# Finished rows scattered straight to the output, a cast moved to ScalarE, and constant matmuls while TensorE waits

## The diff under test

A new last stage, and constant matmuls.

A scattered row now has 257 numbers: the normalised token, the token itself (x), and its index as a number; x and the normalised tokens lie in one tile `pay`. The scratch is filled from an input whose indices are outside the output. The blocks' normalised parts are loaded first, their x and indices behind them. b2 enters as one more matmul per block. VectorE adds the block's output to the x that came along, and GpSimd scatters each finished block to the output; rows of no token fall out by the bounds check. The second scratch, the eight gathers, the final store and the transposed mask are gone. The cast of the hidden layer goes from GpSimd to ScalarE, behind the block's gelu. `busy` multiplies the identity by itself into a bank that is free, 512 columns each, at nine places of TensorE's program.

```diff
+        pay = sb("pay", [P, T, ROWW])            # ROWW = 2 * D + 1
+        x = pay[:, :, D:2 * D]
+        def busy(pe, bank, n):
+            for _ in range(n):
+                pe.matmul(ps[:, bank, :], ident16[:], ident16[:].unsqueeze(1).to_broadcast([P, N // P, P]), start=True, stop=True)
...
             for it in groups():                  # attention_pe
+                if it == 0:
+                    pe.wait_ge(s_mt, 1)
+                    busy(pe, 2, 8)
...
+            busy(pe, 6, 3)
+            pe.wait_ge(s_x, 2)
+            busy(pe, 6, 4)
+            pe.wait_ge(s_mv, 2)
+            busy(pe, 6, 3)
             ln_pe(pe, 1)
+            busy(pe, 4, 3)
+            pe.wait_ge(s_xf, 4)
+            busy(pe, 4, 2)
...
+            busy(pe, 7, 3)                       # behind router_pe(pe, 0)
             pe.wait_ge(s_l0, 2)
...
             pe.wait_ge(s_fk, 3 * G)
+            busy(pe, 6, 4)
+            pe.wait_ge(s_yw, T)
+            busy(pe, 6, 9)
+            pe.wait_ge(s_mv, 3)
+            busy(pe, 6, 3)
             ln_pe(pe, 2)
             pe.wait_ge(dma["fcw"], 16)
             features_pe(pe)
+            busy(pe, 6, 2)
+            pe.wait_ge(s_x, 4)
+            busy(pe, 6, 4)
+            pe.wait_ge(s_mv, 4)
+            busy(pe, 6, 2)
+            pe.wait_ge(s_ly, 4)
+            busy(pe, 6, 2)
             ln_pe(pe, 3)
+            busy(pe, 4, 2)
             pe.wait_ge(dma["small"], 5 * 16)
             router_pe(pe, 1)
+            busy(pe, 4, 3)
+            pe.wait_ge(s_gm, 2)
+            busy(pe, 4, 4)
             pe.wait_ge(s_mk, 2)
...
-            for t in range(T):
-                pe.transpose(ps[0:E1, 6 + t // 4, ...], gt[:, MA, t, :], ident[:]).then_inc(s_mT, 1)
...
             y = ps[:, 2 + b % 2, 0:2 * D].rearrange("p (v n) -> p v n", v=2)      # block_output
+            pe.matmul(ps[:, 2 + b % 2, 0:2 * D], oh8[:, b:b + 1].to_broadcast([E1, P]),
+                      b2hl[:].rearrange("e v n -> e (v n)"), start=True, stop=False)
...
+            pe.wait_ge(s_sc[0], 16 * TB)
+            busy(pe, 0, 9)
+            pe.wait_ge(s_sc[1], 16 * TB)
+            busy(pe, 0, 6)
             pe.wait_ge(s_wl, 2 * E1)
...
-            for t in range(T):
-                last = pe.matmul(ps[:, 4 + t // 4, ...], maskT[:, t * P:(t + 1) * P], b2s[:], start=True, stop=True)
-            last.then_inc(s_b2, 1)
...
-                    dve.tensor_reduce(ys_rows[:, b - 2, :], y, AX.X, ALU.add).then_inc(s_ye, 1)
+                    link(dve.scalar_tensor_tensor(out=ys_rows[:, b - 2, :], in0=y[:, 0], scalar=th[:, 3:4],
+                                                  in1=xs_rows[:, b - 2, D:2 * D], op0=ALU.mult, op1=ALU.add))
+                    dve.scalar_tensor_tensor(out=ys_rows[:, b - 2, :], in0=y[:, 1], scalar=th[:, 3:4],
+                                             in1=ys_rows[:, b - 2, :], op0=ALU.mult, op1=ALU.add).then_inc(s_ye, 1)
...
-                cast(hT[:, b % 4, 0, :], h32[:, b % 4, :]).then_inc(s_h1h, 1)       # GpSimd
-            pool.wait_ge(s_ys, 64)
-            for t in range(T):
-                pool.indirect_dma_start(out=y_tok[:, t, :], out_offset=None, in_=ys_d, ...)
+            def scattered(b):
+                pool.wait_ge(s_ye, b + 1)
+                if b % 4 == 0:
+                    pool.wait_ge(s_ii, b // 4 + 1)
+                pool.indirect_dma_start(out=out_d, out_offset=bass.IndirectOffsetOnAxis(
+                    ap=ids_i[:, b:b + 1], axis=0), in_=ys_rows[:, b, :], in_offset=None, bounds_check=B * N - 1, oob_is_err=False)\
+                    .then_inc(s_fin, 16)
+            for b in range(NB):
+                scattered(b)
...
+                act.wait_ge(s_h1, HC1 * (b + 1))                                    # ScalarE
+                if b >= 4:
+                    act.wait_ge(s_y1, b - 3)
+                act.activation(hT[:, b % 4, 0, :], h32[:, b % 4, :], ACT.Copy).then_inc(s_h1h, 1)
```

More of the change, by code:

```diff
@@ L44 @@
 WS = 64.0
+ROWW = 2 * D + 1
 ROW = {}
@@ L53, with build @@
 ROWS = _at
-def build(nc, x_d, out_d, rows_d, ident_d, tri_d, ctx_d, wq_d, wk_d, wv_d, wo_d, cols_d, fmq_d,
+def build(nc, x_d, out_d, rows_d, ident_d, tri_d, ctx_d, wq_d, wk_d, wv_d, wo_d, cols_d, fmq_d, unused_d,
           wgate_d, wdown_d, wrouter_d, fcw_d, wr_d, w1_d, b1_d, w2_d, b2_d):
@@ L63, in sem @@
             return ctx.enter_context(nc.semaphore(name))
-        x = sb("x", [P, T, D])
+        pay = sb("pay", [P, T, ROWW])
+        x = pay[:, :, D:2 * D]
         rows = sb("rows", [P, ROWS])
@@ L82, in build @@
         wkm = stage[:, 4096:5120]
-        cols = sb("cols", [P, 4])
+        cols = sb("cols", [P, 6 + T])
         fbias = sb("fbias", [P, 2])
@@ L92, in build @@
         identb = sb("identb", [P, P], BF16)
-        big = sb("big", [P, 5 * 2048 + T * NH * P], F16)
+        big = sb("big", [P, 4 * 2048 + T * NH * P], F16)
         ctxT = sb("ctxT", [P, 2 * B, P])
@@ L110, in build @@
         qn = work[:, 6144:8192].rearrange("p (z h d) -> p z h d", z=2, h=NH)
-        qs = big[:, 5 * 2048:].rearrange("p (t h a d) -> p t h a d", t=T, h=NH, a=2)
+        qs = big[:, 4 * 2048:].rearrange("p (t h a d) -> p t h a d", t=T, h=NH, a=2)
         qT = sb("qT", [P, 3, G, N], F16)
@@ L121, in build @@
         o0 = work[:, 0:GT * 2 * N].rearrange("p (i a n) -> p i a n", i=GT, a=2)
-        norm = big[:, 8192:10240].bitcast(F32)
+        norm = big[:, 0:2048].bitcast(F32)
         s0T, s0R = norm[:, 0:N].rearrange("p (i r) -> p i r", r=R1), norm[:, N:2 * N]
@@ L137, in build @@
         maskb = sb("maskb", [P, T, 8], BF16)
-        maskT = work[0:E1, 5120:6144]
-        qs_flat = big[:, 5 * 2048:]
+        qs_flat = big[:, 4 * 2048:]
         wdf, wgf = stage[:, 0:2048], stage[:, 2048:2304]
@@ L155, in build @@
             .rearrange("p (b g n) -> p b g n", b=B, g=NG)
-        qT1 = big[:, 5 * 2048 + 8192:].bitcast(F32).rearrange("p (i n) -> p i n", i=GT)
+        qT1 = big[:, 4 * 2048 + 8192:].bitcast(F32).rearrange("p (i n) -> p i n", i=GT)
         e1 = (eh_flat.rearrange("p (j n) -> p j n", j=G + 1),
@@ L170, in build @@
         kT_flat = kT[:].rearrange("p w b h k -> p (w b h k)")
-        zeros = kT_flat[:, 0:2 * NB * P].bitcast(F32)
-        xs_rows = work[:, 0:NB * P].rearrange("p (b d) -> p b d", b=NB)
-        ys_rows = work[:, NB * P:2 * NB * P].rearrange("p (b d) -> p b d", b=NB)
+        xs_rows = work[:, 0:NB * ROWW].rearrange("p (b d) -> p b d", b=NB)
+        ys_rows = work[:, NB * ROWW:NB * (ROWW + D)].rearrange("p (b d) -> p b d", b=NB)
         xsT = kT_flat[:, 0:2 * NB * P].rearrange("p (v n) -> p v n", v=2)
@@ L177, in build @@
         h32 = stage[:, 1024:3072].rearrange("p (z n) -> p z n", z=4)
-        y_tok = stage[:, 0:1024].rearrange("p (t d) -> p t d", t=T)
+        ids_i = sb("ids_i", [P, NB], U32)
+        oh8 = sb("oh8", [E1, NB], F16)
+        b2hl = sb("b2hl", [E1, 2, D], F16)
         e8 = sb("e8", [P, 6, 8])
@@ L187, in build @@
         b1s = sb("b1s", [P, NB, HC1])
-        xs_d = nc.dram_tensor("sorted_tokens", (NB * P, D), F32, kind="Internal").ap()
-        ys_d = nc.dram_tensor("sorted_outputs", (NB * P, D), F32, kind="Internal").ap()
+        xs_d = nc.dram_tensor("sorted_tokens", (NB * P, ROWW), F32, kind="Internal").ap()
         ps = ctx.enter_context(nc.psum_tensor("ps", [P, 8, 512], F32))
@@ L233, in build @@
         s_sp = sem("maxima_tables_zeroed")
[L234 to L237, removed]
+        s_oh = sem("block_expert_rows")
+        s_b2 = sem("b2_split")
         s_zs = sem("scratch_zeroed")
@@ L241, in build @@
         s_b1 = sem("block_biases")
-        s_sc = sem("tokens_scattered")
+        s_sc = [sem(f"tokens_scattered{r}") for r in range(2)]
         s_xl = [sem(f"blocks_loaded{r}") for r in range(4)]
+        s_xr = [sem(f"block_residuals_loaded{r}") for r in range(4)]
+        s_id = sem("token_ids")
+        s_ii = sem("slot_ids")
         s_bt = sem("blocks_transposed")
@@ L247, in build @@
         s_ye = sem("block_outputs_out")
-        s_ys = sem("block_outputs_stored")
-        s_yg = [sem(f"outputs_gathered{r}") for r in range(2)]
         s_wh = sem("expert_weights_hi")
@@ L753, in ln_pe @@
                 pe.wait_ge(s_xn, T * k + t + 1)
-                pe.transpose(ps[:, 6 + t // 4, (t % 4) * P:(t % 4 + 1) * P], xn[:, t, :], ident[:]).then_inc(s_xt, 1)
+                pe.transpose(ps[:, 6 + t // 4, (t % 4) * P:(t % 4 + 1) * P], pay[:, t, 0:D] if k == 3 else xn[:, t, :],
+                             ident[:]).then_inc(s_xt, 1)
         def halves(ap):
@@ L838, in _ @@
                 sp.dma_start(dst, src).then_inc(dma["small"], 16)
-            sp.wait_ge(s_zr, 1)
-            sp.dma_start(xs_d.rearrange("(b p) d -> p b d", p=P), zeros.rearrange("p (b d) -> p b d", b=NB)).then_inc(s_zs, 16)
+            sp.dma_start(xs_d.rearrange("(b p) d -> p b d", p=P), unused_d.unsqueeze(1).to_broadcast([P, NB, ROWW]))\
+              .then_inc(s_zs, 16)
             sp.wait_ge(s_proj, 2 * len(PROJ))
```

(79 more changed lines are left out.)

## The program it belongs to

```python
def _L1_ffn_ref(x, Wr, br, W1, b1, W2, b2):          # x: the normalised tokens
    route_logits = jnp.einsum('bsd,de->bse', x, Wr) + br
    selected_expert = jnp.argmax(jax.nn.softmax(route_logits, axis=-1), axis=-1)
    out = jnp.zeros_like(x)
    for e in range(8):
        h = jax.nn.gelu(jnp.einsum('bsd,dh->bsh', x, W1[e]) + b1[e], approximate=False)   # 128 -> 512
        y = jnp.einsum('bsh,hd->bsd', h, W2[e]) + b2[e]
        out = jnp.where((selected_expert == e)[..., None], y, out)
    return out
...
x = x + jnp.tanh(g_xattn[0]) * _L0_xattn_ref(_layernorm(x), ctx_1024, ...)   # 16 heads of 64, softmax
x = x + jnp.tanh(g_ffn[0])   * _L0_ffn_ref(_layernorm(x), ...)               # 8 experts, top 2, capacity
x = x + jnp.tanh(g_xattn[1]) * _L1_xattn_ref(ctx_1024, ctx_1024, _layernorm(x), ...)
x = x + jnp.tanh(g_ffn[1])   * _L1_ffn_ref(_layernorm(x), ...)
return x
```

## Where the time went without the edit

| what | value |
|---|---|
| time, median of 3 | 407.11 us |
| profiled execution: its own time / span in the profile | 408.36 / 406.5 us |
| busy: PE / DVE / ACT / POOL | 317.6 / 245.0 / 174.8 / 172.9 us |
| mean granted TensorE clock | 0.849 |
| gathers of finished rows, L1287 | 8, 952 ns each on POOL |
| GpSimd's casts of the hidden layer, L1170 | 15, 618 ns each |
| VectorE's remainder L1146 / sum of halves L1151 | 691 / 418 ns each, 15 of each |

### Its profile

How to read it: one execution, slowest core, us unless ns; L and a number is a source line. 1 busy time by engine, 2 the same in 40 slices (tenths; PEclk the granted TensorE clock), 3 DMA queues, 4 the chain that set the end, 5 groups by cost and what they waited for, 6 DMA issues and landing times.

```text
span 406.5 us, 5775 instructions
## 1 busy us (share of the span) xinstructions
PE 317.6 (78%) x1960; PEld 165.1 (41%) x1960; DVE 245.0 (60%) x619; ACT 174.8 (43%) x343; POOL 172.9 (43%) x197
## 2 busy tenths in 40 slices
PE   1979979557989999994899469999999853079940
PEld 0334434334433345473464234333335442068730
DVE  5895885653777775346368945457666657136631
ACT  2355955726666664503629030245553311056600
POOL 6613853925557655794024420022321402513343
PEclk9996996756999999997689976699999965569965
DMA  8500000400000000002000000011122000131022
GB/s 251 183 1 0 2 0 1 168 0 2 1 2 2 3 0 2 2 28 78 0 2 0 0 0 3 1 52 54 55 70 88 1 0 8 51 93 27 27 65 84
DMA packets 14443, 14.30 MB, mean 35 GB/s; under 512 B 2760, under 2 KB 10960, under 8 KB 14288
## 3 DMA queue, kind: packets, MB, share of 16 engines
q1 hardware_dynamic: 13904, 12.90, 10.0%
q0 software_dynamic: 512, 1.05, 0.9%
HBM read 10.83 MB, written 3.01 MB: 34 GB/s over the span
## 4 chain that ended last, share of the span: by engine, by line
PE 54%; POOL 14%; DVE 13%; issue 8%; ACT 5%; DMA 4%; SPq 1%; POOLq 0%; ACTq 0%; DVEq 0%
PE ps L606 8%; PE ps L1544 6%; POOL el L534 6%; PE ps L1438 4%; PE ps L446 4%; PE ps L1587 3%; PE ps L1452 3%; PE ps L1599 2%; PE ps L615 2%; PE ps L624 2%; PE ps L594 2%; PE ps L640 2%; PE ps L635 2%; PE ps L645 2%; POOL sorted_tokens L1278 2%
## 5 line engine op out<-in xcount | busy, mean ns | idle before, releaser
L534 POOL TENSOR_TENSOR el<-e,eh 128x512 f16<-128x512 f32 x40 | 45.9, 1158 | 38.0 <-ACT eh L524 37.7
L720 DVE TENSOR_REDUCE qT<-ps 128x2 f32<-128x308 f32 x64 | 28.0, 472 | 30.8 <-PE ps L606 30.8
L1270 POOL TENSOR_TENSOR big<-stage,big 128x512 f16<-128x512 f32 x16 | 18.5, 1179 | 62.0 <-ACT big L1404 62.0
L521 ACT ACTIVATE e<-ps 128x512 f32<-128x512 f32 x40 | 24.0, 599 | 33.0 <-PE ps L391 26.4
L606 PE MATMUL ps<-kT,big 64*128 64x308 f32 x128 | 34.2, 527 | 1.8 <-DVE qT L720 1.8
L546 DVE TENSOR_REDUCE mx<-ps 128x2 f16<-128x308 f32 x64 | 27.8, 479 | 5.7 <-PE ps L377 4.7
L606 PEld LDWEIGHTS ps<-kT,big 64*128 64x128 f32 x128 | 15.4, 205 | 27.6 <-DVE qT L720 20.2
L1438 PE MATMUL ps<-stage,ctxT 128*128 128x512 f32 x48 | 24.7, 664 | 0.1
L377 PE MATMUL ps<-kT,qT 128*128 128x154 f16 x128 | 19.8, 263 | 5.9 <-DVE mx L546 3.3
L1544 PE MATMUL ps<-big,work 128*128 128x512 f16 x96 | 22.9, 400 | 1.7 <-DVE work L1051 1.7
L524 ACT ACTIVATE eh<-ps 128x512 f16<-128x512 f32 x40 | 23.9, 597 | 0.0
(11 more groups left out here) (249 smaller groups left out, 707.6 us busy)
## 6 DMA issues: line engine op xcount, KB each, us to landing
stage<-w_in SPq DMA_DIRECT2D x16, 256.0 KB, 2.9
stage<-wdown_in SPq DMA_DIRECT2D x1, 1024.0 KB, 4.8
sorted_tokens<-kT SPq DMA_DIRECT2D x1, 960.0 KB, 7.8
work<-sorted_tokens SPq DMA_DIRECT2D x3, 256.0 KB, 3.3
sorted_outputs<-work SPq DMA_DIRECT2D x3, 256.0 KB, 2.3
stage<-wk_in SPq DMA_DIRECT2D x1, 512.0 KB, 3.5
x<-x_in SPq DMA_DIRECT2D x1, 512.0 KB, 7.2
stage<-wv_in SPq DMA_DIRECT2D x1, 512.0 KB, 8.0
```

What stands on the lines that cost most here:

```text
L521: act.activation(e32[:, slot, :], ps[:, s_bank(i), :], ACT.Exp).then_inc(s_e, 1)
L534: pool.tensor_tensor(el[:, g % 2, slot, :], e32[:, slot, :], eh[:, g % 2, slot, :], ALU.subtract).then_inc(s_el, 1)
L720: dve.tensor_reduce(mx1[:, g % 2, t, 2 * u:2 * u + 2], ps[:, 6 + u, 0:2 * M].rearrange("p (j m) -> p j m", j=2), AX.X, ALU.max, negate=Tru ...
```

## Expected

The prediction took the last expert layer's end and TensorE at half clock after waits as the bounds. From 407 us it took 9 for the end and 10 for the constants, giving 388 us, between 380 and 397.

## Timing with the edit

The kernel now needs 2.6% less time.

The changed kernel takes 395.87 us (median of 4 runs, 395.02 to 396.66) against 407.48 before: a ratio of 0.974, 95% interval 0.969 to 0.979. The profiled execution has a span of 393.5 us, against 406.5. The forecast was 388, between 380 and 397.

The account below looks back on a forecast made before the run.

Parts of the forecast that it names:

- The end: End of the last expert layer: shorter tail, less the slower loop and wider rows, gains 9 us.
- 13.5 us off the tail: Behind the last hidden matmuls: 21.6 us of store, gathers and final sum shrink to some 8 us.
- gave 4.5 back: Last expert layer: 4 us lost in the block loop and perhaps 0.5 us to wider rows.
- 8 us of remaining work: Tail: the last block's gelu, cast, remainder, output matmuls, sums, scatter and its landing take some 8 us.
- the only limit: Block loop: ScalarE, with gelu and cast, becomes the limit at 1.9 us a block against TensorE's 1.63.
- The wider rows: Scatter and load of sorted tokens: rows of 1028 bytes instead of 512 cost perhaps 0.5 us.
- The constants: Stretches where TensorE limits at half clock after waiting: constant matmuls hold the clock up, 10 us likely.
- two thirds of 15 us: All stretches with constants: 15 us at most, 10 likely, since fillers have gaps and some obstruct real work.
- Feature attention: From 246 to 256 us with surroundings, clock 0.53: full clock would give back about 6 us.
- First gate: From 193 to 202 us, clock 0.68, with its neighbour to 206: full clock would give back about 5 us.
- Last norm and router: Last layer norm, router and first blocks: full clock would give back about 4 us.
- The other side: Clock stays low, constants delay nine places, blocks reach 3 us: loop loses 20 us, about 411; slower has chance 0.02.

## Review

### Why the direction was right and the size was not

The main cause of the 11.6 us is the new end of the last expert layer: with it alone, without a constant matmul, the kernel took 399.07 us, 8.4 us less than before. The constants gave another 3.2 us (399.07 to 395.87), and on the old kernel 2.2 us (407.45 to 405.29).

**The end: forecast 9 us, measured 8.4.** The forecast took 13.5 us off the tail, for the store, the eight gathers and the final sum, and gave 4.5 back. Behind the last hidden matmuls 21.6 us became 10.0, so the tail shrank by 11.6: the forecast's 8 us of remaining work was too short by 2, since the last output matmuls waited 0.9 us for VectorE's sums of the block two before, whose outputs lie in the same PSUM bank, and the last scatter 1.4 us for the one before it on GpSimd (1.12 us each, 0.3 to 0.65 between them). Against it the loop lost less than forecast. The forecast made ScalarE, with gelu and cast, the only limit, at 1.9 us a block against 1.63 before. The pace was 1.76 against 1.69 by the chain (1.63 was the sum of two matmul groups only), and from the first hidden matmuls to the last the 15 blocks took 26.6 us instead of 25.0: they lost 1.6 us and not 4. ScalarE (17.92 of 18.5 us busy) and TensorE with its new b2 matmul (18.30) share the limit: without that matmul, 0.21 us a block, ScalarE was busy for 15.61 of 16 us and the pace fell only to 1.72. The wider rows cost 0.53 us from scatter to transposes, as forecast. That the 9 us came out so close is partly luck: the miss in the tail and the miss in the loop, about 2 us each, cancelled.

**The constants: forecast 10 us, measured 3.2. This is the step that failed**: "two thirds of 15 us", with the losses by fillers that stand in the way taken to be inside the remaining third. Mainly the constants did not hold the clock where it was worth most, the feature attention, where nearly all of the forecast worth was there to be had. At the first gate and the last router the worth itself was put too high, since other engines then end last: with the clock at 1.00 about 2.5 of 5 us and 2 of 4 came through.

- *Feature attention, forecast 6 as the most.* The constants stand ahead of the stage. Their last long group ended at 229.3 us, TensorE then idled 2.5 us while VectorE did statistics, and the clock read 0.63 from 231 to 233.5 us and 0.50 behind that. It came back to 0.95, but inside the stage TensorE and VectorE take turns, with TensorE busy for 4.92 of 6.2 us and idle for up to 0.64 us at a time, and from 246 us it was 0.50 again. The stage shrank by 0.9 us. With the 2.5 us filled and one constant matmul in each of the first eight turns, the clock was 1.00 from 230 to 252 us, the stage shrank by 4.6 us more and the kernel took 390.65 us. So nearly the forecast 6 us were there; the change left most of them. Which of the two fillings matters more stays open, as they were put in together.
- *First gate, forecast 5 as the most.* The first matmuls went from 5.30 us to 2.76, but ScalarE's silu and cast (four of about 1 us, back to back) then ended last, TensorE idled 1.8 us behind them, and the next twelve matmuls fell to 0.50 and took 5.30 us, more than the 4.45 before. 1.4 us were left. With that gap filled by eight more constants the twelve took 2.76 us, and TensorE then waited 1.43 us for VectorE's mask: 2.5 us in all, and from there the clock is not what ends last. In that profile it then fell again (0.57 from 205 to 209 us), and by the end of the layer the gain was gone.
- *Last norm and router, forecast 4 with the first blocks.* 1.4 us up to the first scatter and 0.65 at the first transposes and hidden matmuls came through. There the constants stand between real matmuls up to the router's, and the clock was 1.00 from 321 to 330 us, where the kernel before had 0.82 from 324 to 331 us and then 0.50.
- *Ahead of the blocks the constants cost 0.6 to 2.1 us.* From the first scatter to the first transposes it took 15.02 us without any constants and 17.15 in the change, and between 15.64 and 17.12 in three variants that share these constants. In the change the loads were issued at 349.86; in three profiles in which the transposes wait for it the first load takes 2.9 to 3.0 us, so the rows were there at about 352.8 (an estimate from those two numbers), but the transposes began at 354.98 by the chain, behind 15 constants of 0.42 us each at half clock. With these 15 left out, the transposes followed the load at once and the clock was 0.50 there; the time was the same (395.92 us). They began as late as 348.69, 4.2 us behind the landing of the first four scatters, for which the trace names no releaser. Between lie the 15 register loads of the blocks' experts; that these take the time was not tried.

By the profiles of the change with and without constants, 3.3 us apart, that is 3.7 us from the first attention to the first scatter, 0.65 at the first block and 0.3 in the rest, less 2.1 ahead of the blocks; the last 0.8 us lie before the end of the first attention, where the change and four variants with the same constants up to there differ by 2.3 us from one another.

The Trainium skill's page "TensorE: Matmul & The Clock Gate", section "Part 1: The HAM clock gate (the "warmup" mystery)", says that the throttled state is the default and activity releases it; the trace agrees, with 1.00 through the filled feature attention and 0.50 in parts of the same stretch unfilled. The same page's section "A second HAM failure mode: psum-queue depth-cycling" describes a clock that goes up and down because TensorE idles briefly between groups of matmuls; the unfilled feature attention agrees with it, 0.95 and then 0.50 with no idle gap over 0.64 us in the stretch between.

The other side that the forecast named, blocks of 3 us by slow row scatters, did not come: the pace was 1.76 us, and the scatters to the output stayed hidden until the last two. Its price of 411 us does not follow from its own terms: 407 less 13.5 of tail, plus 20 in the loop and 0.5 for the rows, is 414, and the delays by constants would come on top.

### What to carry to other kernels

Scattering finished rows from inside the loop, with what they need carried along, takes the store, the gather and the final sum off the tail; look then at which engine the moved work fills. Constants that hold TensorE's clock brought most, in this kernel, where they also filled the gaps inside the stage, and little where they stood only ahead of it: read the granted clock by stretch, find each fall, and look at the gap right before it. Ask of each filler what it delays when it runs at half clock, and of each stage sped up which other engine ends last then.

### What the runs showed of the hardware that was not expected

In the changed kernel the clock fell to 0.50 at about 246 us, behind a stretch in which TensorE was busy for 4.92 of 6.2 us and never idle for more than 0.64 us at a time; with one 512-column matmul in each of these turns, and the 2.5 us ahead of the stage filled, it was 1.00 from 230 to 252 us. It also fell in an idle time of 1.8 us, and shortly behind one of 1.43 us.

Executions differ by where it falls. The change and four variants that are the same up to the end of the first attention took 182.93 to 185.22 us to there, with a clock of 1.00 from 100 to 110 us in the three shortest and of 0.83 and 0.85 in the two longest. The kernel before ran from 403.6 to 408.9 us with mean granted clocks from 0.872 to 0.850, and with the constants alone from 401.8 to 407.4.
